# A two-layer graph attention kernel: residual sums by an accumulating DMA, ELU in a wide and a narrow pass, and the mean row by an opening matmul

**Trace summary.** One profiled execution on the slowest core, in us unless ns is written; L12 is line 12 of the kernel. 1 busy time (PEld: TensorE's weight loads), 2 busy tenths in 40 slices (PEclk: granted clock), 3 DMA queues, 4 the chain that ended last, 5 costly groups with the idle time before them and its releaser, 6 DMA issues.

```text
span 1917.9 us, 43987 instructions
## 1 busy us (share of the span) xinstructions
PE 1821.2 (95%) x13952; PEld 1752.5 (91%) x13952; DVE 1737.0 (91%) x2915; ACT 1250.3 (65%) x2993; POOL 636.6 (33%) x1018
## 2 busy tenths in 40 slices
PE   4899999999999999999999999999999999999997
PEld 3899999989999899999989999999999989999897
DVE  5989899898898989989899998999989899898997
ACT  4757667685666856667566675676757676576754
POOL 1523415153151522406234061451614425153000
PEclk9999999999999999999999999999999999999999
DMA  6642211272112721136111470114601245000101
GB/s 151 69 45 45 23 34 32 37 131 36 39 38 39 131 25 44 37 56 113 21 46 35 65 116 10 49 38 70 112 1 52 45 83 89 18 7 12 45 23 34
DMA packets 58413, 100.61 MB, mean 52 GB/s; under 512 B 3904, under 2 KB 49728, under 8 KB 54080
## 3 DMA queue, kind: packets, MB, share of 16 engines
q0 software_dynamic: 4608, 33.56, 17.8%
q1 hardware_dynamic: 53568, 64.11, 10.6%
HBM read 181.40 MB, written 16.91 MB: 103 GB/s over the span
## 4 chain that ended last, share of the span: by engine, by line
PE 74%; DVE 14%; issue 7%; ACT 2%; DVEq 1%; DMA 1%; POOL 0%; SPq 0%; ACTq 0%; POOLq 0%
PE acc L784 20%; PE acc L786 19%; PE acc L785 19%; PE ps_w L746 11%; DVE g_lo L401 6%; DVE g_full L386 5%; PE ps_h L734 3%; ACT g_hi L648 1%; PE acc L746 1%; DVE expy L490 1%; DVE stat L415 1%; DMA g_full<-in_L_gnn_a 1%; ACT wh L637 0%; PE ps_h L767 0%; DVE xres L495 0%
## 5 line engine op out<-in xcount | busy, mean ns | idle before, releaser
L784 PE MATMUL acc<-v_hi,g_hi 128*128 128x258 f32 x4096 | 1209.0, 295 | 64.3 <-DVE g_lo L401 51.0
L786 PE MATMUL acc<-v_hi,g_lo 128*128 128x258 f32 x4096 | 1163.0, 284 | 0.0
L785 PE MATMUL acc<-v_lo,g_hi 128*128 128x258 f32 x4096 | 1160.6, 283 | 0.0
L648 ACT ACTIVATE g_hi<-g_full 128x1024 fp32r<-128x1024 f32 x512 | 541.9, 1059 | 585.8 <-PE acc L786 542.1
L784 PEld LDWEIGHTS acc<-v_hi,g_hi 128*128 128x128 f32 x4096 | 778.5, 190 | 89.1 <-DVE g_lo L401 41.2
L785 PEld LDWEIGHTS acc<-v_lo,g_hi 128*128 128x128 f32 x4096 | 780.2, 190 | 2.2
L786 PEld LDWEIGHTS acc<-v_hi,g_lo 128*128 128x128 f32 x4096 | 777.9, 190 | 0.0
L386 DVE SCALAR_TENSOR_TENSOR g_full<-beta_b,r_col,adj_t 128x512 f32<-128x512 f32 x1024 | 739.7, 744 | 31.6 <-issue 10.1
L401 DVE TENSOR_TENSOR g_lo<-g_full,g_hi 128x1024 fp32r<-128x1024 f32 x512 | 625.7, 1222 | 102.0 <-ACT g_hi L648 95.5
L344 POOL TENSOR_TENSOR vareps<-moment,eps 128x1 f32<-128x1 f32 (+1 forms) x244 | 119.9, 491 | 796.4 <-DVE moment L421 794.7
L746 PE MATMUL ps_w<-wcat,hcol 128*128 128x258 f32 x960 | 248.3, 381 | 0.0
(11 more groups left out here) (60 smaller groups left out, 1084.3 us busy)
## 6 DMA issues: line engine op xcount, KB each, us to landing
adj_t<-in_adj POOLq DMA_DIRECT2D x32, 1024.0 KB, 13.8
xres<-in_x SPq DMA_DIRECT2D x32, 512.0 KB, 11.4
out_x<-xres SPq DMA_DIRECT2D x32, 512.0 KB, 6.0
beta_b<-beta_rows SPq DMA_DIRECT2D x16, 768.0 KB, 4.3
x_in<-in_x SPq DMA_DIRECT2D x96, 128.0 KB, 2.1
beta_b<-beta_rows SPq DMA_DIRECT2D x16, 256.0 KB, 3.4
wcat<-in_L_gnn_W SPq DMA_DIRECT2D x2, 256.0 KB, 7.0
g_full<-in_L_gnn_a SPq DMA_DIRECT2D x2, 256.0 KB, 8.7
```

Of the source, the lines that this page charges most:

```text
L648: nc.scalar.activation(g_hi[:, s % GS, :, :], g_full[:, s % GS, :, :], ACT.Copy).then_inc(g_hi_made, 1)
L784: nc.tensor.matmul(acc[t][:, 0:FW], hi, v_hi[:, kt, :], start=(kt == 0), stop=False)
L785: nc.tensor.matmul(acc[t][:, 0:FW], hi, v_lo[:, kt, :], start=False, stop=False)
L786: ins = nc.tensor.matmul(acc[t][:, 0:FW], lo, v_hi[:, kt, :], start=False, stop=(kt == T - 1))
```

**Starting point.**

| what | value |
|---|---|
| time, median of 3 (lowest to highest) | 1922.67 us (1921.08 to 1929.96) |
| the profiled execution: its own time, its span | 1919.59 us, 1917.9 us |
| TensorE busy (matmul) | 1821.2 us, 95% |
| VectorE busy | 1737.0 us, 91% |
| ScalarE busy | 1250.3 us, 65% |
| GpSimd busy | 636.6 us, 33% |
| granted TensorE clock, mean | 0.99 |
| TensorE waiting for `g_lo` of VectorE before line 784, by the waits | 51.0 us in 66 waits |
| TensorE waiting there for the accumulators' copy by ScalarE | 10.2 us in 5 waits |
| adjacency load, 1024 KB, issue to landing (median) | 13.8 us |
| residual load of `x`, 512 KB | 11.4 us |
| store of the output, 512 KB | 6.0 us |

**Task.**

```python
# x (8, 2048, 256) f32, adj (8, 2048, 2048) int32 of 0 and 1
def attention(h, adj, W, a):            # one layer, without its activation
    Wh = h @ W
    f1, f2 = Wh @ a[:256], Wh @ a[256:]
    e = leaky_relu(f1[:, :, None] + f2[:, None, :], 0.2)
    e = where(adj == 0, -large, e)      # a row of zeros becomes a plain mean of Wh
    return softmax(e, axis=-1) @ Wh

h = maximum(layernorm(x), 0)
x = x + attention(h, adj, W0, a0)       # layer 0
h = maximum(layernorm(x), 0)
x = x + elu(attention(h, adj, W1, a1))  # layer 1
```

**Patch.** Rows without neighbours: the values are raised by a factor exp(40), and each accumulator is opened by a matmul of a tile of tiny constants (2^-95 in two rows) with the mean of `Wh` in a high and a low row. Where a row has neighbours that part is too small to matter; where it has none it is all that there is. The count column and the select fall away. The chunk's quotient goes to `expy`, which now has four tiles: in layer 0 ScalarE writes it, in layer 1 ScalarE writes the exponential, VectorE takes min(e, 1) - 1 for two tiles in one wide pass, and then the maximum of that and the quotient in one narrow pass for each tile. GpSimd then issues one accumulating DMA per chunk that adds `expy` to `xres`; ScalarE waits for it before it writes `expy` for the next chunk, the store of the output waits for it, and so does the normalisation of layer 1's rows.

```diff
@@ -30,6 +30,9 @@
 SLOPE = 0.2
 EPS = 1e-5
 FLOOR = -80.0
+RAISE = 40.0
+TINY = 2.0 ** -95
+LOW = 32
 class Phase:
@@ -102,9 +105,11 @@
         ident_f = sb("ident_f", [P, P])
         ones = sb("ones", [P, P])
         hmean_b = sb("hmean_b", [P, K2, P])
-        wh_mean = sb("wh_mean", [P, 2, FV])
+        mean_r = sb("mean_r", [P, 2, FW], F32R)
+        tiny_r = sb("tiny_r", [P, P], F32R)
+        raise_b = sb("raise_b", [P, 1])
         acc_sb = sb("acc_sb", [P, TC, FW])
-        expy = sb("expy", [P, 2, F])
+        expy = sb("expy", [P, TC, F])
         beta_r = sb("beta_r", [T, P])
         stat = sb("stat", [P, 8, 6])
         moment = sb("moment", [P, 8, 2])
...
@@ -250,7 +257,6 @@
             def residual_after(graph, parity, c):
                 sp.wait_ge(out_stored[c], 16 * (graph - 1))
-                sp.wait_ge(out_made, 16 * (graph - 2) + 4 * c + 4)
                 residual(graph, parity, c)
             def residual(graph, parity, c):
@@ -259,7 +265,7 @@
                              x_rows[graph, :, TC * c:TC * c + TC, :]).then_inc(lead_loaded[c] if lead else res_loaded[c], 16)
             def store(graph, parity, c):
-                sp.wait_ge(out_made, 16 * graph + 4 * c + 4)
+                sp.wait_ge(out_added[c], 16 * (graph + 1))
                 sp.dma_start(out_rows[graph, :, TC * c:TC * c + TC, :],
                              xres[:, parity, TC * c:TC * c + TC, :]).then_inc(out_stored[c], 16)
...
@@ -353,8 +360,21 @@
                 nc.gpsimd.tensor_tensor(shift[:, cols], zero[:, 0:lot], scaled[:, cols],
                                         ALU.subtract).then_inc(rstd_steps, 4 * lot - 3)
+            def chunk_add(ph, c):
+
+                if ph.layer == 0:
+                    pool.wait_ge(z_made, 16 * ph.graph + 4 * c + 4)
+                    wait(pool, res_loaded[c], 16 * ph.graph)
+                else:
+                    pool.wait_ge(elu_made, 16 * ph.graph + 4 * c + 4)
+                pool.dma_start(xres[:, ph.parity, TC * c:TC * c + TC, :], expy[:, :, :],
+                               accum_op=ALU.add).then_inc((out_added if ph.layer else x1_added)[c], 16)
+
             def phase(ph):
                 for s in range(STEPS):
+                    late, at = before(ph, s // NQ)
+                    if late is not None and s % NQ == (7 if late.layer else 6):
+                        chunk_add(late, at)
                     if ph.next is not None and s in TILE_AT:
                         tile_rstd(ph.next.p, TILE_AT[s])
                     if s in ph.adj_at:
...
@@ -407,7 +428,7 @@
                 elif ph.layer == 0:
                     dve.wait_ge(x_loaded[t % XS], 16 * (T // XS * (ph.graph - 2) + t // XS + 1))
                 else:
-                    dve.wait_ge(x1_made, 16 * ph.graph + t + 1)
+                    dve.wait_ge(x1_added[t // TC], 16 * (ph.graph + 1))
                 wait(dve, rstd_steps, 4 * (16 * ph.p + t - 7))
             def tile_stats(ph, t):
@@ -446,62 +467,37 @@
                 nc.vector.tensor_tensor(v_lo[:, pair, 0:FV], wh[:, pair, 0:FV], v_hi[:, pair, 0:FV].bitcast(F32),
                                         ALU.subtract).then_inc(v_lo_made, 1)
-            def end_shift(ph, c):
-
-                return 2 if ph.layer == 0 and c == NC - 1 else 0
-
-            def chunk_ready(ph, c, q):
-
-                if q == 2 + end_shift(ph, c):
-                    dve.wait_ge(fix_steps, 3 * (NC * ph.p + c) + 1)
-                    dve.wait_ge(mean_kept, ph.p + 1)
+            def mean_rest(n, odd):
+
+                dve.wait_ge(mean_kept, n + 1)
+                nc.vector.scalar_tensor_tensor(
+                    out=mean_r[LOW:LOW + 1, odd, 0:F], in0=ps_h[LOW:LOW + 1, 0, 0:F], scalar=1.0 / N,
+                    in1=mean_r[LOW:LOW + 1, odd, 0:F].bitcast(F32), op0=ALU.mult, op1=ALU.subtract).then_inc(mean_low, 1)
             def chunk_end(ph, c, q):
                 k = NC * ph.p + c
-                q -= end_shift(ph, c)
-                if q == 1:
+                j = 16 * ph.graph + 4 * c
+                if q == 2:
                     dve.wait_ge(acc_kept, 4 * k + 4)
-                    nc.vector.tensor_scalar(alone[:], acc_sb[:, :, F + 1], 0.0, None,
-                                            ALU.is_equal).then_inc(fix_steps, 1)
-                if q == 2:
-                    nc.vector.copy_predicated(
-                        acc_sb[:, :, 0:FV], alone[:].unsqueeze(2).broadcast_to([P, TC, FV]),
-                        wh_mean[:, ph.odd, :].unsqueeze(1).broadcast_to([P, TC, FV])).then_inc(fix_steps, 1)
-                if q == 3:
-                    dve.wait_ge(fix_steps, 3 * k + 2)
-                    nc.vector.reciprocal(rden[:], acc_sb[:, :, F]).then_inc(fix_steps, 1)
-                if q in (4, 5) and ph.layer == 0:
-                    if q == 4:
-                        dve.wait_ge(fix_steps, 3 * k + 3)
-                        wait(dve, res_loaded[c], 16 * ph.graph)
-                    for t in (2 * q - 8, 2 * q - 7):
-                        row = xres[:, ph.parity, TC * c + t, :]
-                        nc.vector.scalar_tensor_tensor(out=row, in0=acc_sb[:, t, 0:F], scalar=rden[:, t:t + 1],
-                                                       in1=row, op0=ALU.mult, op1=ALU.add).then_inc(x1_made, 1)
-                if q in (5, 7) and ph.layer == 1:
-
-                    lot = (q - 5, q - 4)
-                    j = 16 * ph.graph + 4 * c
+                    nc.vector.reciprocal(rden[:], acc_sb[:, :, F]).then_inc(rden_made, 1)
+                if q in (5, 6) and ph.layer == 1:
+                    lot = (2 * q - 10, 2 * q - 9)
+                    dve.wait_ge(exp_made, j + lot[1] + 1)
+                    both = expy[:, lot[0]:lot[0] + 2, :]
+                    nc.vector.tensor_scalar(both, both, 1.0, -1.0, ALU.min, ALU.add).then_inc(low_made, 2)
+                    dve.wait_ge(low_made, j + lot[1] + 1)
                     for t in lot:
-                        dve.wait_ge(elu_parts, j + t + 1)
-                        e = expy[:, t % 2, :]
-                        nc.vector.scalar_tensor_tensor(out=e, in0=e, scalar=1.0, in1=acc_sb[:, t, 0:F],
-                                                       op0=ALU.min, op1=ALU.add).then_inc(elu_half, 1)
-                    for t in lot:
-                        dve.wait_ge(elu_half, j + t + 1)
-                        row = xres[:, ph.parity, TC * c + t, :]
-                        nc.vector.scalar_tensor_tensor(out=row, in0=expy[:, t % 2, :], scalar=-1.0, in1=row,
-                                                       op0=ALU.add, op1=ALU.add).then_inc(out_made, 1)
+                        nc.vector.scalar_tensor_tensor(
+                            out=expy[:, t, :], in0=acc_sb[:, t, 0:F], scalar=rden[:, t:t + 1], in1=expy[:, t, :],
+                            op0=ALU.mult, op1=ALU.max).then_inc(elu_made, 1)
             def phase(ph):
                 for s in range(STEPS):
                     c, q = s // NQ, s % NQ
                     late, at = before(ph, c)
-                    if late is not None:
-                        chunk_ready(late, at, q)
                     has_tile = ph.next is not None and s + 1 in TILE_AT
                     if has_tile:
                         rows_ready(ph.next, TILE_AT[s + 1])
@@ -525,6 +521,8 @@
                             top(ph.next.p)
                         if s == FACTOR_AT + 1:
                             arguments(ph.next.p)
+                        if s == SPREAD_AT + 1:
+                            mean_rest(ph.next.p, ph.next.odd)
                         if s >= REST_AT:
                             values_rest(ph.next.p, s - REST_AT)
@@ -540,10 +538,14 @@
                                 accum_out=wcat[:, n, k, F + i:F + i + 1])
                             ins.then_inc(wcat_made, 1)
                             dve.wait_ge(wcat_made, 4 * n + 2 * k + i + 1)
-                nc.vector.memset(v_hi[:, :, F + 1:F + 2].bitcast(F32), 1.0)
+                nc.vector.memset(v_hi[:, :, F + 1:F + 2].bitcast(F32), 0.0)
                 nc.vector.memset(v_lo[:, :, F + 1:F + 2].bitcast(F32), 0.0)
-                nc.vector.memset(wh_mean[:, :, F:F + 1], 1.0).then_inc(vconst_made, 1)
+                nc.vector.memset(tiny_r[:].bitcast(F32), 0.0)
+                nc.vector.memset(mean_r[:, :, F:FW].bitcast(F32), 0.0).then_inc(vconst_made, 1)
                 dve.wait_ge(vconst_made, 1)
+                for row in (0, LOW):
+                    nc.vector.memset(tiny_r[row:row + 1, :].bitcast(F32), TINY)
+                nc.vector.memset(mean_r[0:1, :, F:F + 1].bitcast(F32), 1.0).then_inc(vconst_made, 1)
             def lead_columns(t):
                 dve.wait_ge(h_turned, t + 1)
...
@@ -613,7 +615,7 @@
                 n = ph.p
                 act.wait_ge(args_made, 2 * n + 2)
                 nc.scalar.activation(r_col[:, ph.odd, :], f2_rel[:], ACT.Exp, scale=1.0 - SLOPE)
```

(59 more changed lines are left out.)

**Estimate beforehand.** The prediction took TensorE to bound the kernel nearly everywhere and VectorE at phase handovers. It summed 1922.7 - 40 (handover idle) + 28 (opening matmuls) + 4 (end) to about 1915 us, range 1893 to 1948.

**Effect.** Run time went up by 0.78%.

| what | before | after |
|---|---|---|
| time, median of 9 runs each (lowest to highest) | 1922.67 us (1918.42 to 1930.35) | 1939.34 us (1934.02 to 1941.56) |
| ratio after to before, 95% interval | | 1.0078 (1.0058 to 1.0099) |
| the profiled execution: its time, its span | 1919.59 us, 1917.9 us | 1939.34 us, 1937.7 us |

The change made the kernel 0.8% slower. From the page after: the engines' busy time; VectorE's low parts `g_lo` and its waits before them; the opening matmuls; the accumulating transfer.

The account below looks back on a forecast made before the run.

Parts of the forecast that it names:

- TensorE bounds nearly everywhere: Whole kernel: TensorE sets the time nearly everywhere, VectorE only where one phase hands over to the next.
- The opening matmuls cost 31 us: TensorE at chunk starts: 256 added matmuls at 0.12 us each, 31 us, charged as 28 because some fill handover idle time.
- VectorE's lighter chunk end: Handovers between phases: removing the select and residual additions from VectorE returns about 40 of TensorE's 55 us idle.
- The last transfer: Kernel end: 512 KB accumulating transfer before the last store, estimated 7 us, less 3 us of VectorE work, 4 us net.
- The way to the other side: Chunk ends: accumulation queued behind a 1 MB load exceeds 15 us, stalls ScalarE 0.6 us on 64 chunks; about 1955 us.

**Why the prediction was wrong.**

The forecast was 1915 us, faster; the kernel took 1939.34 us and was slower. The main cause of the slower time is the opening matmul. The change adds 256 of them to TensorE, the engine that bounds the steps at which a chunk starts. The kernel before with nothing but this part of the change took 1940.43 us against 1925.27, which is 15.2 us more, beside 16.7 us for the whole change (1939.34 against 1922.67); and with every opening matmul issued twice the changed kernel took another 28 to 31 us, or 0.11 to 0.12 us for each. The 45 chunk starts inside phases took 370.5 us before, 390.0 with the opening matmul alone and 389.6 with the whole change. With the loop over graphs written out in both kernels, where the change cost 15.2 us, the traces have 20.6 us more at the chunk starts against 9.1 us less where one phase hands over to the next.

- *TensorE bounds nearly everywhere.* This held. At the 45 chunk starts inside phases the changed kernel lost 19.1 us, 0.42 us for four matmuls; all steps away from chunk starts, handovers and the last phase agreed within 0.1 us.
- *The opening matmuls cost 31 us, of which 28 are charged.* The size held: doubling them added 28.3 us to the attention steps of the traces.
- *VectorE's lighter chunk end gives back about 40 of the 55 us that TensorE idles, since that work lies in or beside the handovers between phases.* This step failed. The attention steps as a whole grew by 11.9 us, so against 28.3 us of added matmuls only 16.4 us came back. TensorE's idle time between its first and last attention matmul fell only from 55.7 to 43.3 us, and of the 55.7 us the 15 handovers had held about four fifths. A window in which VectorE was busy for 29.95 of 30 us was read as a window full of the work that the change removes; the select, its flag and the ELU passes were 4.4 us of it. Most of what kept VectorE busy there was edge weights, the rest of the values and the statistics of the next tiles, which the change leaves alone. At a handover out of layer 0 only 1.0 us of 20.3 was work that the change removes, as the kernel before already held that chunk's select back by two steps, behind the handover; with the loop written out it took 19.88 us before and 19.87 us after, with four opening matmuls added. At a handover out of layer 1 the select and ELU fell from 4.3 to 2.6 us, and it gained 1.4 us. The larger part of the 118.9 us that VectorE lost lay in steps in which TensorE was the later of the two, and there it only became idle time: VectorE's waits for the high part, which ScalarE writes once TensorE has freed its buffer, grew from 95.5 to 209.1 us.
- *The last transfer costs 4 us net at the end.* It cost 2.2 us in the profiled executions, and 3.5 us with the loops written out; the last accumulating transfer landed in 4.5 us (median of all 5.1), not 7.
- *The way to the other side: an accumulation behind a 1 MB load stalls ScalarE, 1955 us.* The slower side came, but not by this. The longest landing was 12.3 us, and no wait of ScalarE for such a transfer appears among its waits (with the loop written out one of 1.5 us does, at the very end).

The sum by what was measured: 1922.7 - 16.4 + 28.3 + 2.2 = 1936.8 us, beside a median of 1939.34. Until the first attention matmul the profiled execution took 58.7 us beside 53.0 before, mostly by a longer wait for the vectors `a`. With the opening matmuls doubled it was 60.9 us and with the loop written out 53.9; why is not known.

One more wait was missed, though it isn't why the change lost. Five handovers sit at the turn of the loop over graphs. In the changed kernel ScalarE did nothing for 3.07 us after its branch at one of them, and TensorE's matmuls then followed at 0.21 us instead of 0.12 for some 3 us, at the lower of its two clock levels (0.52 granted there). With the loop written out the kernel before fell by 16.9 us and the changed one by 19.7, and the change still cost 15.2 us. TensorE idled for 2.8 us before that slow stretch. Such stretches also blur comparisons: two of the 15 handovers hold one with the whole change, and eight with the opening matmul alone, where a handover out of layer 1 took 22.8 us with one and 21.8 without. The Trainium skill, "Runtime: NRT & Kernel Launch", section "Instruction fetch mechanics", says that a taken branch to code outside the fetched pages has to fetch it first and stalls the engine; the idle 3.07 us behind the branch agree with that, and no run here shows the fetch itself.

**What to carry to other kernels.**

Where one engine is full at nearly every step, moving work onto it costs nearly its whole length (28 of 31 us here), while the engine that gives it up may only become idle: price the moved work at the steps at which it lands. Before counting idle time as recoverable, list by line what the busy engine does in that very window, and credit only the lines that the change removes. When work is moved later in an engine's order, see what queues behind it: when the select was put back on VectorE and the rest of the change kept, the accumulating add waited on GpSimd for VectorE's last pass, and the normalisation factors queued behind it cost about 16 us, which went away with the add issued one step later.

**What the runs showed of the hardware.**

- An accumulating transfer of 512 KB from one on-chip tile to another landed in 5.1 us (4.5 to 12.3) and took GpSimd 0.88 us to issue; no compute engine waited for it in the changed kernel, and only the last chunk's delayed the end.
- Turning a loop whose body is two phases long cost 2.3 us (kernel before) and 2.8 us (changed kernel) at each of five handovers, 11.6 and 14.2 us in sum, slow stretches of TensorE included.
- The runs of the kernel before spread over 11.9 us with the loop (1918.42 to 1930.35) and over 1.5 us with it written out (1903.42 to 1904.88), in nine and four runs; why is not shown.
